# Attention and expert kernel: the first half's states ahead of the second half of x, keys of the first batch alone, masks repeated by stride, values and output weights behind the first scores

### Which function is being tuned?

```python
h = einsum('bsd,bdh->bsh', x, cond_W[cat]) + cond_b[cat][:, None, :]     # the states
q, k, v = heads(h @ Wq.T + bq), heads(h @ Wk.T + bk), heads(h @ Wv.T + bv)
scores = (q @ Wq_lsr) @ (k @ Wk_lsr).T * scale                          # causal: -inf above the diagonal
x = x + concat(softmax(scores) @ v) @ Wo.T + bo
y = zX * lap_x(x) + zY * lap_y(x) + zR * x * (1 - x)                     # reaction and diffusion
x = x + sum over the two best of 8 experts of gate_e * (silu(y @ W1_e) * (y @ W2_e)) @ W3_e
```

### What was edited?

SyncE now loads the two bias columns that the keys and queries need, and GpSimd only the one of the values. The causal masks are 128 x 128 instead of four copies side by side, and the mask matmul reads each row four times with a stride of zero. Of the zeroing of `v_pad`, a quarter moves to the second attention step. PE makes the first half's states before it transposes x's second half; keys of batch 0 are projected alone, then queries, keys of batch 1, keys of batches 2 and 3. Value projection, its copy, and the transpose of the output weights with the bias term that uses them stand behind the first, second and third scores. Fillers are 13, 3, 2 and 3 instead of 18, 4, 2 and 6.

```diff
...
+            for i, v in enumerate((bk, bq)):
+                sp.dma_start(cols_in[:, i:i + 1], v.rearrange("(p a) -> p a", a=1)).then_inc(in_cols, 16)
             sp.wait_ge(in_cat, 16)
             gather_weights(range(2))
...
-            for i, v in enumerate((bk, bq, bv)):
...
+            pool.dma_start(cols_in[:, 2:3], bv.rearrange("(p a) -> p a", a=1)).then_inc(in_bv, 16)
+            pool.memset(causal_b[:, :], 0.0).then_inc(c_causal, 1)
             pool.wait_ge(c_causal, 1)
-            pool.affine_select(out=causal_b[:, :, :], in_=causal_b[:, :, :], compare_op=ALU.is_ge, fill=MASKED,
-                               base=0, pattern=[[0, QC], [-1, T]], channel_multiplier=1).then_inc(c_causal, 1)
-            pool.memset(causal_r[:, :, :], 0.0).then_inc(c_causal, 1)
+            pool.affine_select(out=causal_b[:, :], in_=causal_b[:, :], compare_op=ALU.is_ge, fill=MASKED,
+                               base=0, pattern=[[-1, T]], channel_multiplier=1).then_inc(c_causal, 1)
...
-            act.dma_start(proj_w[:, 0, :], wq).then_inc(in_proj, 16)
-            act.dma_start(proj_w[:, 1, :], wv).then_inc(in_proj, 16)
+            act.dma_start(proj_w[:, 0, :], wq).then_inc(in_wq, 16)
...
-                bank = ps_u[:, :] if half else ps_s[0][:, 512:1024]
+                bank = ps_u[:, :] if half else ps_t[:, 512:1024]
...
+            act.dma_start(proj_w[:, 1, :], wv).then_inc(in_wv, 16)
             act.dma_start(proj_w[:, 2, :], wo).then_inc(in_wo, 16)
...
-            copy_v()
...
                 exps(n, 0, QC)
+                if n == 0:
+                    copy_v()
...
-            def slots():
-
-                dve.wait_ge(k_mm, 1)
+            def slots(b):
+
+                bank = ps_u if b else ps_s[0]
+                dve.wait_ge(k_mm, b + 1)
                 for i in range(QC):
-                    last = nc.vector.tensor_scalar(k_slot[:, 0:2, i, :], ps_s[0][:, 0:256].rearrange("h (b t) -> h b t", t=T),
-                                                   bk_fold[:, 0:1], slot_rows[:, i:i + 1], ALU.add, ALU.mult)
+                    last = nc.vector.tensor_scalar(k_slot[:, b, i, :], bank[:, 0:T], bk_fold[:, 0:1], slot_rows[:, i:i + 1],
+                                                   ALU.add, ALU.mult)
                 last.then_inc(k_low, 1)
 
...
-            nc.vector.memset(v_pad[:, :, :], 0.0).then_inc(c_zero, 1)
+            nc.vector.memset(v_pad[:, 0:3 * HALF * QC // 2, :], 0.0).then_inc(c_zero, 1)
+            dve.wait_ge(lsr_tr, 1)
+            nc.vector.tensor_copy(lsrT[:, :, :], ps_s[1][0:RANK, 512:768].rearrange("r (i h) -> r i h", i=2))\
+                .then_inc(lsr_cp, 1)
...
-            slots()
-            dve.wait_ge(wo_tr, 1)
-            nc.vector.tensor_copy(proj_wT[:, 2, :], ps_m[:, 128:256]).then_inc(wo_cp, 1)
+            dve.wait_ge(cb_cp, 1)
+            bias_h(0)
+            slots(0)
+            slots(1)
+            dve.wait_ge(wv_tr, 1)
+            nc.vector.tensor_copy(proj_wT[:, 1, :], ps_s[1][:, 128:256]).then_inc(proj_cp, 1)
+
+            def copy_wo():
+                dve.wait_ge(wo_tr, 1)
+                nc.vector.tensor_copy(proj_wT[:, 2, :], ps_m[:, 0:128]).then_inc(wo_cp, 1)
...
                 if m == 0:
                     bias_h(1)
-                    add_bias()
                 if m == 1:
+                    copy_wo()
                     prepare_coefficients()
+                    nc.vector.memset(v_pad[:, 3 * HALF * QC // 2:2 * HALF * QC, :], 0.0).then_inc(c_zero, 1)
                 if m == 2:
                     late_keys()
+                    add_bias()
                 if m % 4 == 1 and m >= 9:
...
                 if n in (0, 2 * HALF):
                     pe.wait_ge(q_cp, n // (2 * HALF) + 1)
-                    pe.wait_ge(k_low, n // (2 * HALF) + 1)
+                if n in (0, 2):
+                    pe.wait_ge(k_low, b + 1)
+                if n == 0:
+
+                    pe.wait_ge(xT_cp[1], 1)
                 if n == HALF:
                     pe.wait_ge(k_high, 1)
                 if n == 2 * HALF:
                     pe.wait_ge(k_high, 2)
                 if n == 1:
 
-                    pe.wait_ge(v_cp, 1)
+                    pe.wait_ge(proj_cp, 2)
                     pe.wait_ge(hT_cp, 1)
                 if n >= 2:
                     pe.wait_ge(exp_done, n - 1)
...
-                        mm(s_bank(n, i)[32 * c:32 * c + 32, :], ident_b[r:r + 32, r:r + 32], mask[r:r + 32, :, :],
+                        mm(s_bank(n, i)[32 * c:32 * c + 32, :], ident_b[r:r + 32, r:r + 32],
+                           mask[r:r + 32, :].rearrange("t (a s) -> t a s", a=1).to_broadcast([32, QC, T]),
                            start=True, stop=False, skip_group_check=True)
...
-            keep_busy(18, ps_u)
+            keep_busy(13, ps_u)
             pe.wait_ge(in_lsr, 32)
             for i in range(2):
                 last = nc.tensor.transpose(ps_s[1][0:RANK, 512 + 128 * i:640 + 128 * i], lsr_nat[:, i, :], ident[:, :])
             last.then_inc(lsr_tr, 1)
             transpose_x(0)
-            keep_busy(4, ps_u)
+            keep_busy(3, ps_u)
             pe.wait_ge(lsr_cp, 1)
 
             mm(ps_t[:, 0:128], lsrT[:, 1, :], lsrT[:, 0, :].rearrange("r (y x d) -> r x y d", x=QR, y=QC), start=True, stop=True).then_inc(fold_mm, 1)
-            pe.wait_ge(in_proj, 32)
-            for i in range(2):
-                last = nc.tensor.transpose(ps_s[1][:, 128 * i:128 * i + 128], proj_w[:, i, :], ident[:, :])
-            last.then_inc(proj_tr, 1)
-            transpose_x(1)
+            pe.wait_ge(in_wq, 16)
+            nc.tensor.transpose(ps_s[1][:, 0:128], proj_w[:, 0, :], ident[:, :]).then_inc(wq_tr, 1)
             pe.wait_ge(onehot_done, 1)
             mm(ps_m[:, 0:B], cond_b_sb[:, :], onehot[:, :], start=True, stop=True).then_inc(cb_mm, 1)
             keep_busy(2, ps_u)
-            condition(0)
             pe.wait_ge(fold_cp, 1)
             pe.wait_ge(in_wk, 16)
-            pe.wait_ge(in_cols, 48)
+            pe.wait_ge(in_cols, 32)
             pe.wait_ge(c_id_q, 1)
             mm(ps_t[:, 512:640], wk_nat[:, :], fold[:, :], start=True, stop=True)
             mm(ps_t[:, 640:641], fold[:, :], cols_in[:, 0:1], start=True, stop=True)
             mm(ps_t[:, 641:642], ident_q[:, :], cols_in[:, 1:2],
                start=True, stop=True).then_inc(wk_mm, 1)
-            keep_busy(6, ps_u)
+            condition(0)
+            transpose_x(1)
+            keep_busy(3, ps_u)
             pe.wait_ge(wk_cp, 2)
             pe.wait_ge(hT_cp, 1)
-            project_k(0, 2, ps_s[0][:, 0:256])
-            pe.wait_ge(proj_cp, 2)
-            pe.wait_ge(cb_cp, 1)
-            pe.wait_ge(xT_cp[1], 1)
+            project_k(0, 1, ps_s[0][:, 0:128])
+            pe.wait_ge(proj_cp, 1)
+
+            pe.wait_ge(cols_cp, 1)
             project_q(0)
+            project_k(1, 1, ps_u[:, 0:128])
             project_k(2, 2, ps_t[:, 0:256])
-            project_v(0)
-            pe.wait_ge(in_wo, 16)
-            nc.tensor.transpose(ps_m[:, 128:256], proj_w[:, 2, :], ident[:, :]).then_inc(wo_tr, 1)
+            pe.wait_ge(in_wv, 16)
+            nc.tensor.transpose(ps_s[1][:, 128:256], proj_w[:, 1, :], ident[:, :]).then_inc(wv_tr, 1)
             pe.wait_ge(c_id, 3)
             pe.wait_ge(c_causal, 6)
 
...
                 scores(m)
                 if m == 0:
+                    pe.wait_ge(proj_cp, 2)
+                    pe.wait_ge(cb_cp, 1)
+                    project_v(0)
+
+                    pe.wait_ge(k_low, 2)
                     condition(1)
-                    pe.wait_ge(wo_cp, 1)
-                    mm(ps_m[:, 256:384], cols_in[:, 2:3].to_broadcast([D, T]), proj_wT[:, 2, :],
-                       start=True, stop=True).then_inc(bv_mm, 1)
                 if m == 1:
                     project_q(1)
+                    pe.wait_ge(in_wo, 16)
+
+                    pe.wait_ge(v_cp, 1)
+                    nc.tensor.transpose(ps_m[:, 0:128], proj_w[:, 2, :], ident[:, :]).then_inc(wo_tr, 1)
                 if m == 2:
                     pe.wait_ge(q_cp, 2)
                     project_k(HALF, HALF, ps_u[:, :])
+                    pe.wait_ge(wo_cp, 1)
+                    pe.wait_ge(in_bv, 16)
+                    mm(ps_m[:, 128:256], cols_in[:, 2:3].to_broadcast([D, T]), proj_wT[:, 2, :],
+                       start=True, stop=True).then_inc(bv_mm, 1)
                 if m == 3:
                     pe.wait_ge(bias_done, 1)
                 for u in range(4):
```

More of the change, by code:

```diff
@@ L111, in adaln_attention_reaction_moe @@
         ident_b = sb("ident_b", [128, 128], BF16)
-        causal_b = sb("causal_b", [T, QC, T], BF16)
-        causal_r = sb("causal_r", [T, QC, T], BF16)
+        causal_b = sb("causal_b", [T, T], BF16)
+        causal_r = sb("causal_r", [T, T], BF16)
         head_rows = sb("head_rows", [128, QR, QC])
@@ L247, in adaln_attention_reaction_moe @@
         in_cond_b = sem("in_cond_b")
```

(60 more changed lines are left out.)

### What did one profiled run look like?

One profiled execution on the slowest core, in us unless ns is written; L12 is line 12 of the kernel. 1 busy time (PEld: TensorE's weight loads), 2 busy tenths in 40 slices (PEclk: granted clock), 3 DMA queues, 4 the chain that ended last, 5 costly groups with the idle time before them and its releaser, 6 DMA issues.

```text
span 130.1 us, 3687 instructions
## 1 busy us (share of the span) xinstructions
PE 121.7 (94%) x1059; PEld 86.1 (66%) x1059; DVE 99.3 (76%) x281; ACT 92.3 (71%) x394; POOL 89.0 (68%) x158
## 2 busy tenths in 40 slices
PE   5989999899999999999999989999899999999980
PEld 5968554355655756555557867677678877887970
DVE  4965589978699979798899957977947674889542
ACT  0150889999888899989989857686558785776510
POOL 6989799999988539977586077678754765665000
PEclk9999999999999999999999999999999999999999
DMA  2667999999999900001011222112643321151152
GB/s 52 172 181 211 300 180 317 273 325 307 307 312 307 310 8 0 5 20 61 20 46 43 64 64 85 44 46 80 169 116 80 102 67 38 45 167 44 48 160 81
DMA packets 14269, 17.09 MB, mean 131 GB/s; under 512 B 2084, under 2 KB 12968, under 8 KB 14153
## 3 DMA queue, kind: packets, MB, share of 16 engines
q1 hardware_dynamic: 11321, 14.06, 36.2%
q0 software_dynamic: 1504, 2.24, 6.9%
q10 hardware_dynamic: 1424, 0.56, 1.6%
HBM read 13.31 MB, written 9.85 MB: 178 GB/s over the span
## 4 chain that ended last, share of the span: by engine, by line
PE 68%; DMA 8%; issue 6%; DVE 5%; ACT 5%; POOL 4%; SPq 2%; POOLq 0%; DVEq 0%; ACTq 0%
PE ps_s L1478 12%; PE ps_t L1494 12%; PE ps_m L1512 7%; PE ps_t L1666 6%; POOL y_lines L712 4%; PE ps_s L1474 4%; DMA x_nat<-in_x_dram 3%; PE ps_s L1641 3%; PE ps_s L1645 3%; PE ps_s L1642 3%; DMA w_nat<-y_lines 2%; ACT probs L829 2%; DMA y_lines<-w_nat,x_tiles 2%; PE ps_t L1526 1%; PE ps_s L1611 1%
## 5 line engine op out<-in xcount | busy, mean ns | idle before, releaser
L829 ACT ACTIVATE probs<-ps_s,neg_max 128x128 f32<-128x128 f32 x128 | 45.7, 413 | 3.1 <-DVE neg_max L975 2.9
L829 ACT ACTIVATION_READ_ACCUMULATOR probs<-ps_s,neg_max 128x1 f32 x128 | 32.4, 253 | 0.0
L712 POOL DMA_INDIRECT y_lines<-w_nat,x_tiles x21 | 20.7, 984 | 12.4 <-ACT w_nat L891 6.3
L975 DVE TENSOR_REDUCE neg_max<-ps_s 128x4 f32<-128x512 f32 x32 | 20.8, 682 | 5.4 <-PE ps_s L1478 5.3
L705 POOL DMA_INDIRECT sorted_du<-pay,place_i x16 | 15.7, 980 | 5.8 <-issue 3.2
L1478 PE MATMUL ps_s<-k_slot,qT 32*128 32x512 f32 x64 | 18.0, 640 | 0.0
L1494 PE MATMUL ps_t<-ident,probs 128*128 128x128 f32 x128 | 17.8, 279 | 0.0
L1666 PEld LDWEIGHTS ps_t<-w_sb,hiddenT 128*128 128x128 f32 x100 | 13.5, 190 | 6.3 <-issue 4.5
L1666 PE MATMUL ps_t<-w_sb,hiddenT 128*128 (+1 forms) x100 | 16.8, 290 | 0.7 <-ACT hiddenT L886 0.5
L983 DVE COPY probsT<-ps_t 128x512 f32<-128x512 f32 x25 | 15.9, 665 | 0.6 <-PE ps_t L1494 0.5
L1494 PEld LDWEIGHTS ps_t<-ident,probs 128*128 128x128 f32 x128 | 13.9, 141 | 3.2 <-issue 2.7
(11 more groups left out here) (289 smaller groups left out, 255.2 us busy)
## 6 DMA issues: line engine op xcount, KB each, us to landing
sorted_du<-blank_rows SPq DMA_DIRECT2D x1, 5850.0 KB, 21.7
w_nat<-in_L_ffn_W_dram SPq DMA_DIRECT2D x2, 1024.0 KB, 8.4
x_tiles<-sorted_du SPq DMA_DIRECT2D x25, 65.0 KB, 1.8
w_nat<-y_lines SPq DMA_DIRECT2D x4, 256.0 KB, 3.0
x_nat<-in_x_dram SPq DMA_DIRECT2D x2, 256.0 KB, 3.5
y_lines<-x_tiles SPq DMA_DIRECT2D x1, 512.0 KB, 6.8
cond_w_sb<-in_L_cond_W_dram SPq DMA_DIRECT2D x6, 64.0 KB, 2.5
out_dram<-x_nat SPq DMA_DIRECT2D x3, 128.0 KB, 1.8
```

Source lines behind the costliest of these rows:

```text
L712: pool.indirect_dma_start(out=y_lines, out_offset=bass.IndirectOffsetOnAxis(ap=x_tile(t)[:, D:D + 1].bitcast(I32), axis=0), in_=y_tile(t), ...
L829: last = nc.scalar.activation(probs[:, n % 3, i, :], ps_s[z][:, T * i:T * i + T], ACT.Exp, bias=neg_max[:, z, i:i + 1], accum_out=row_sum[ ...
L975: nc.vector.tensor_reduce(neg_max[:, n % 2, QC * i:QC * i + QC], s_bank(n, i).rearrange("i (c j) -> i c j", c=QC), AX, ALU.max, negate=True)\
```

### What were the times without the change?

| what | value |
|---|---|
| time, median of 3 runs (lowest, highest) | 131.93 us (131.88, 133.18) |
| profiled execution: its own time, its span | 131.84 us, 130.1 us |
| busy over the span: PE, DVE, ACT, POOL | 94%, 76%, 71%, 68% |
| first 5 us: PE, DVE, ACT busy | 3.41, 3.06, 0.00 us |
| 5 to 9 us (4 us) | 3.67, 3.30, 1.59 us |
| 9 to 14.77 us (5.77 us) | 5.77, 3.48, 1.90 us |
| 14.77 to 24 us (9.23 us) | 9.02, 7.15, 8.63 us |
| 30 to 60 us (30 us) | 29.95, 26.43, 26.98 us |
| value projection of the first half, piece of the chain | 0.89 us |
| first exponential on ACT starts | 16.94 us |
| ACT's copy of the first values | 0.61 us |
| DVE's copy of the output weights | 0.29 us |

### What was predicted before the run?

The prediction took the chain of waits to bound the start and PE to set the pace afterwards. A 3.2 us earlier start, cut to 1.8 us by work given back, made 131.9 - 1.8 = 130.1 us, range 128.8 to 132.0.

### What happened to the run time?

New time over old: 1.0466, so slower.

The changed kernel is slower: 140.0 us (median of 4 runs, 137.8 to 141.74) against 132.56 us, a ratio of 1.0466 (95% interval 1.029 to 1.0641). The mean granted clock of its four runs was 0.938 to 0.962.

What follows compares the result with a forecast made beforehand.

Steps and rivals of the forecast that it cites:

- a step begun earlier on PE carries to the end: PE, almost without a gap from 30 to 60 us: an earlier start should last to the end, unless a new wait eats it.
- the start gains 3.2 us: First 25 us: first scores at 11.5 us instead of 14.77, first exponentials at 13.7 instead of about 16.9, 3.2 us earlier.
- some 2.6 us of it after the first exponentials: ACT gains about 2.6 us, as the values' product and their copy now stand among the first exponentials.
- what was allowed for it: Among the first exponentials: 0.6 us on ACT given back for the values' product and their copy.
- DVE's later memset and copies: DVE, between second and third row maxima: memset's last quarter 1.1 us, output weights 0.3; gain shrinks to 1.3 to 2.4 us.
- a clock that stays low through the start with fewer fillers: PE until the first scores: slower rate adds some 2.5 to 3 us, giving 132.8 us; slower by over 1%: chance 0.08.
- a copy of 0.3 us on DVE: DVE between the second and third row maxima: the output weights take 0.3 us, delaying its copy of the first transposed probabilities.

### Why was the prediction wrong?

The main cause of the loss is one addition on DVE that the change moved two attention steps later. The output bias needs the output weights, whose transpose was put behind the second scores and whose product with the value bias behind the third, so the sum came at 22.72 us, where it had been done by about 18.3 us. POOL waits for it in program order with all its later work, stood still for 6.4 us, and began this work 2.7 us later than before. Its reaction terms were then late, PE idled for 2.71 us at 42 us, and the granted clock fell to 0.50, the lower of its two levels (1.2 GHz), for the next 16.95 us although PE was busy all through them. With that addition alone made late in the kernel before, it took 141.77 us instead of 132.52; with POOL's wait for it moved behind other work, the changed kernel took 132.21 us; with 2.4 us of filler work in PE's gap, the terms still late, 133.32 us.

What the prediction said, step by step:

- That a step begun earlier on PE carries to the end unless a new wait eats it, as PE works nearly without a gap from 30 to 60 us. This is the step that failed: the new wait was POOL's for the bias, and the sum had no term for it. A PE without gaps says that no wait was longer than PE's own work, not that none was close. POOL and DVE delivered the first reaction terms at 42.95 us, and PE took them up at 43.01 us: there was no slack. A lead of PE alone ends there, and a delay on POOL shows: with the change POOL's terms were ready 2.08 us later (42.68 us instead of 40.60), and PE took them up 2.06 us later.
- That the start gains 3.2 us and some 2.6 us of it after the first exponentials. The profiled executions reach 3.2 us only at their best. With the new start, in five kernels, the first exponential came at 14.17 to 15.38 us; with the old start, in three, at 16.94 to 17.32 us. The changed kernel itself was the latest of the five, 1.56 us ahead of the kernel before. With POOL's wait for the bias moved in the same way in both kernels, the new start led by 3.15 us at the first scores and by 2.5 us at the second (18.12 - 15.64) and the fourth (24.22 - 21.75), so the loss between the first and second scores, where the values are now made, was 0.67 us, about what was allowed for it.
- That DVE's later memset and copies delay the first transposed probabilities and cut the gain to 1.8 us there. This was the wrong place: with POOL's wait moved in both kernels, the lead was still 2.3 us at the ninth scores. It fell to 1.0 us at the reaction terms, which wait for a queue of POOL that begins when the expert weights land at 20.5 us. Putting the terms ahead of a rounding in this queue was not enough (132.4 us), as DVE's two sums of them then took 2.53 us beside POOL's work; with this work moved away too, the kernel took 131.12 us against 131.97 us for the kernel before.
- That the risk is a clock that stays low through the start with fewer fillers, for 132.8 us. The clock was indeed what most of the loss came through, but the place was wrong and the size too small: it fell in the middle of the attention, after a gap, and cost 7.46 us there. With the new start and its fewer fillers the clock held at 1.00 when the gap was filled. A slower start did show in part: in the changed kernel's execution the four transposes of x's first half took 1.06 us and the three fillers behind them 0.85 us, against 0.60 and 0.49 us with POOL's wait moved, and its first states began 1.22 us later (8.72 instead of 7.50 us). The granted clock reads 1.00 in both executions there, so the profile does not show why.
- What was left out altogether: that POOL waits for the bias. The move of the output weights was priced as a copy of 0.3 us on DVE, and what POOL does with their product was put at nothing.

Of such gaps the Trainium skill says in "TensorE: Matmul & The Clock Gate", section "HAM oscillation — how this bites in real kernels", that work after a wait which lowered the clock starts cold. The traces agree: 0.50 right behind the 2.71 us without work, and 1.00 where fillers stood in it.

### What carries over to other kernels?

When an operation is moved later, list every engine that waits for its semaphore, and follow each one's program order to the next place where it meets the busiest engine; a small addition off the path can hold a whole queue. A busy engine with no visible wait may have arrived just in time, so look at when its inputs were ready and not only at whether it waited. Price an idle gap of TensorE by the work behind it too: here 2.7 us of waiting cost 7.5 us more at half clock, and fillers in the gap took 6.7 us off the kernel's time.

### What did the runs show of the hardware?

The clock did not come back with the work: it stayed at 0.50 for 16.95 us with PE busy in all of them, and in the kernel before with only the bias late it was 0.50 from 45.64 to 62.50 us. It can be back sooner: in the changed kernel with POOL's wait for the bias moved behind other work, a fall at 83 us was over by 87 us. What decides this stays open.

A DVE sum of two SBUF tensors stood still while GpSimd worked. A sum of 128 x 128 took 338 to 346 ns alone, and 2269 ns while GpSimd did a rounding and an addition one after the other, ending 0.15 us after them. With these two moved away, both sums took 343 to 346 ns and the kernel 131.12 us instead of 132.4 us (in these two series the kernel before took 131.97 and 132.07 us). The changed kernel paid for this too: its two sums of the first reaction terms took 1.52 us, beside such an addition, and 0.79 us before.

The page "SBUF — State Buffer" of the Trainium skill, section "Who interferes with whom", says that a DVE instruction with two SBUF inputs contends with a GpSimd instruction that reads SBUF. The trace agrees: the sum took 2269 ns beside the casts and the addition, and 343 ns without them. Here the wait went on from one GpSimd instruction to the next.

The repeated masks cost PE nothing: a mask matmul that reads each row four times with a stride of zero took 0.37 to 0.39 us, one that reads four copies 0.38 to 0.39 us.
